# Mixture-of-experts kernel: which of GpSimd's weight-split units stand ahead of the next tile's gather and scatter

## The chip, the cores and the metric

One core of a Trainium2 chip runs the kernel. The time is device time in microseconds, the median of several runs. Engines are named as the profile names them: PE (TensorE) with its weight loads PEld, DVE (VectorE), ACT (ScalarE), POOL (GpSimd), SP (SyncE).

## The reference

An image block of 8 x 16 x 16 positions with 256 channels goes through axial attention (rows and columns) with a residual, and then through a mixture of 8 experts, of which each of the 2048 tokens uses two. All of it is float32:

```python
probs = jax.nn.softmax(jnp.einsum('td,ed->te', xt, gate_w), axis=-1)
expert_weights, expert_indices = jax.lax.top_k(probs, 2)
expert_weights = expert_weights / expert_weights.sum(-1, keepdims=True)
x1 = jax.nn.silu(jnp.einsum('ti,eoi->teo', xt, w1))
x3 = jnp.einsum('ti,eoi->teo', xt, w3)
expert_outs = jnp.einsum('teo,eio->tei', x1 * x3, w2)
...
out = jnp.einsum('tai,ta->ti', sel, expert_weights)      # sel: the two chosen experts' rows
t = t + out
```

Each expert has w1 and w3 of 1024 x 256 and w2 of 256 x 1024.

## The kernel before

A first phase (to about 105 us) does the attention; a short second one sorts the tokens by expert into tiles of 128 slots; the third, from about 124 us to the end, runs the experts. Only the third is touched.

**Experts and tiles.** `experts` is called once by each engine with that engine's own `tile` function, so each engine walks the same list: 8 experts, each with at least 4 tiles, 36 tiles here. Every expert but the last first has three tiles written out (PREP = 3, `nth` 0 to 2; tiles 0, 1 and 2 below), then a hardware loop over the rest (`nth` is None). While an expert runs, the next one's weights are prepared in these three tiles. There are two sets of prepared weights; experts use them in turn (`par` 0 for the first, third, ... expert, called even below; 1 for the others, odd).

**Preparing weights.** Matrices are split into a high and a low part, in fp32r, and each product is three matmuls (hi x hi, hi x lo, lo x hi). The 12 units of an expert (0 to 3 from w1, 4 to 7 from w3, 8 to 11 from w2) each pass through three engines:

- DVE transposes the unit from `raw` into one of four buffers `wT` (`prep_unit`, L1038), and first waits until the low part of the unit four before is done (`prep_lo >= n + 1 - len(wT)`), as that unit's buffer is used again.
- ACT copies it to the high part (L677).
- POOL subtracts, which gives the low part (`prep_lo_unit`, L384, which waits for ACT).

In each of the three tiles, DVE, ACT and POOL each do four units. The `raw` buffers are filled by SP with the weights of the expert after next, as soon as their four units are transposed (L415).

**One tile on PE** does, for each quarter q of the 1024 hidden columns, `up` (x times w1 and w3), `hidden_t` (transposes), and `down` (times w2), in an order written by hand; `tokens(j + 1)` transposes the gathered rows of the next tile ahead of `down` of quarter 1. ACT applies silu (L695) and copies high parts (L699); DVE multiplies (`hidden`, L1013), makes low parts (`hidden_lo`, L1017) and weights the result into `y_sb` (`weighted`, L1024). `down` of a quarter waits for `hidden_lo` of that quarter.

**One tile on DVE**, in order: two units, `hidden` 0, `weighted` of the tile before, a unit, `hidden` 1, `hidden_lo` 0, `hidden` 2, the fourth unit, `hidden_lo` 1, `hidden_lo` 2, `hidden` 3, `tokens_lo`, `hidden_lo` 3.

**One tile on POOL**, in order: wait until PE has transposed the rows of this tile, then `gather(j + 1)` (L561 copies the column of indices, L557 is the indirect DMA into `xg`); `scatter(j - 1, j)` (L569, L573; it waits for `y_sb` and adds it to the output in DRAM); then the four split units of this tile.

Of the kernel before, what the change touches and what calls it, by code (L numbers as in the profile page):

```python
# [31 lines left out]
PREP = 3  # L32
# [9 lines left out]
QC = QW // P  # L42
IC = I // P
UNITS = 12
BLK = 32
QUART = P // BLK
SPAN = 64
# [52 lines left out]
def build(nc, x, Wq, bq, Wk, bk, Wv, bv, Wo, bo, sigma, gate_w, w1, w2, w3, out):  # L100
# [4 lines left out]
    with ctx:  # L105
        def sb(name, shape, dt=F32, stack=ctx):
            return stack.enter_context(nc.sbuf_tensor(name, shape, dt))
# [153 lines left out]
        wT = [sb(f"wT{n}", [P, 512]) for n in range(4)]  # L261
# [78 lines left out]
        def experts(eng, tile, packed=False, prep=True):  # L340

            def one(e, par, first=False, more=True):
                low = 0 if first else TILES_MIN
                if packed:
                    span = eng.value_load(tile_span[0:1, bass.ds(e, 1)], min_val=TILES_MIN * SPAN, max_val=SPAN * SPAN - 1)
                    begin, end = span % SPAN, span // SPAN
                else:  # L350
                    begin = eng.value_load(tile_bound[0:1, bass.ds(e, 1)], min_val=low, max_val=TILES_MAX - TILES_MIN)
                    end = eng.value_load(tile_bound[0:1, bass.ds(e + 1, 1)], min_val=TILES_MIN, max_val=TILES_MAX)
                peeled = PREP if more and prep else 1
                for n in range(peeled):
                    tile(begin + n, e, par, n, first and n == 0, more)
                with eng.Fori(begin + peeled, end) as j:
                    tile(j, e, par)

            one(0, 0, first=True)
            with eng.Fori(0, E // 2 - 1) as pair:  # L360
                one(pair * 2 + 1, 1)
                one(pair * 2 + 2, 0)
            one(E - 1, 1, more=False)

        def prep_src(u, banks):

            src = banks[u % len(banks)]
            return src[:] if u >= 8 else src[:].rearrange("p (q w) -> p q w", w=QW)

        def prep_dst(u, w13, w2T):  # L370

            if u >= 8:
                return w2T[:, 2 * (u - 8):2 * (u - 8) + 2, :].rearrange("p c d -> p (c d)")
            which, k, h = u // 4, u // 2 % 2, u % 2
            return w13[:, k, 2 * h:2 * h + 2, which, :]

        def units_of(nth, e, more):

            each = UNITS // PREP
            return [((e + 1) * UNITS + u, u) for u in range(nth * each, (nth + 1) * each)] if more else []  # L380

        def prep_lo_unit(eng, ns, n, u, par, banks):
            eng.wait_ge(prep_hi, n + 1)
            ns.tensor_tensor(prep_dst(u, w13_lo[par], w2T_lo[par]), prep_src(u, banks),  # L384
                             prep_dst(u, w13_hi[par], w2T_hi[par]).bitcast(F32), ALU.subtract).then_inc(prep_lo, 1)
# [5 lines left out]
        def _(sp):  # L391
# [14 lines left out]
            def load_raw(e):  # L406


                for n, w in enumerate((w1, w3, w2)):
                    sp.wait_ge(prep_t, (e - 1) * UNITS + (n + 1) * UNITS // 3)  # L410
                    width = (I if n == 2 else D) // QUART
                    for a in range(QUART):
                        src = w[bass.ds(e, 1), :, a * width:(a + 1) * width].rearrange("e (b r) d -> r (e b) d", r=BLK)
                        dst = raw[n][a * BLK:(a + 1) * BLK, :].rearrange("r (b d) -> r b d", d=width)
                        sp.dma_start(dst, src).then_inc(raw_in[n], 16)  # L415
# [24 lines left out]
        def _(pool):  # L440
# [119 lines left out]
            def gather(j):  # L560
                nc.gpsimd.tensor_copy(gather_idx[:], slot_row[:, bass.ds(j, 1)]).then_inc(gather_idx_set, 1)  # L561
                pool.wait_ge(gather_idx_set, j)
                gather_rows(gather_idx[:, 0:1])

            def scatter(j, nth):

                pool.wait_ge(scattered, nth * 16)
                apart(pool)
                nc.gpsimd.tensor_copy(scatter_idx[:], slot_row[:, bass.ds(j, 1)]).then_inc(scatter_idx_set, 1)  # L569
                pool.wait_ge(scatter_idx_set, nth)  # L570
                pool.wait_ge(y_ready, nth + 1)
                apart(pool)
                pool.indirect_dma_start(out=out, out_offset=bass.IndirectOffsetOnAxis(ap=scatter_idx[:, 0:1], axis=0),  # L573
                                        in_=y_sb[:], in_offset=None, compute_op=ALU.add).then_inc(scattered, 16)

            def tile(j, e, par, nth=None, first=False, more=False):
                pool.wait_ge(xg_t, j + 1)
                gather(j + 1)
                if not first:
                    scatter(j - 1, j)  # L580
                for n, u in units_of(nth, e, more):
                    prep_lo_unit(pool, nc.gpsimd, n, u, 1 - par, wT)

            gather_rows(slot_row[:, 0:1])
            experts(pool, tile)
# [7 lines left out]
        def _(act):  # L593
# [76 lines left out]
            def first_hi(a, b):  # L670

                for u in range(a, b):
                    prep_hi_unit(u, u, 0, FT)
# [7 lines left out]

            first_hi(8, UNITS)
            act.wait_ge(second_ready, 1)
# [18 lines left out]
            def tile(j, e, par, nth=None, first=False, more=False):  # L702
                units = iter(units_of(nth, e, more))

                def unit():
                    for n, u in units:
                        prep_hi_unit(n, u, 1 - par, wT)
                        break

                silu(j, 0)  # L710
                unit()
                unit()
                silu(j, 1)
                hidden_hi(j, 0)
                silu(j, 2)
                unit()
                hidden_hi(j, 1)
                hidden_hi(j, 2)
                silu(j, 3)
                tokens_hi(j + 1)  # L720
                hidden_hi(j, 3)
                unit()
# [6 lines left out]
        def _(dve):  # L729
# [196 lines left out]
            def first_lo(a, b):  # L926

                for u in range(a, b):
                    prep_lo_unit(dve, nc.vector, u, u, 0, FT)
# [96 lines left out]
            def prep_unit(n, u, e):  # L1026
# [4 lines left out]
                if u >= 8:  # L1031
                    c = 2 * (u - 8)
                    src = raw[2][:].rearrange("p (b c s) -> p c b s", c=IC, s=BLK)[:, c:c + 2]
                else:
                    k, c = u // 2 % 2, u % 2 * 4
                    src = raw[u // 4][:].rearrange("p (b c s k) -> p k c b s", b=QUART, c=IC, k=KC)[:, k, c:c + 4]
                dst = wT[u % len(wT)][:].rearrange("p (x y s) -> p x y s", x=src.shape[1], s=BLK)
                nc.vector.transpose(dst, src).then_inc(prep_t, 1)  # L1038

            def tile(j, e, par, nth=None, first=False, more=False):  # L1040
                units = iter(units_of(nth, e, more))

                def unit():
                    for n, u in units:
                        prep_unit(n, u, e + 1)
                        break

                unit()
                unit()
                hidden(j, 0)  # L1050
                if not first:
                    weighted(j)
                unit()
                hidden(j, 1)
                hidden_lo(j, 0)
                hidden(j, 2)
                unit()
                hidden_lo(j, 1)
                hidden_lo(j, 2)
                hidden(j, 3)  # L1060
                tokens_lo(j + 1)
                hidden_lo(j, 3)
# [5 lines left out]
            ch.link(nc.vector.tensor_tensor(slot_gate[:], GB[:, 2 * TCOLS:3 * TCOLS], slot_gate[:], ALU.add))  # L1068
            first_lo(10, UNITS)
            experts(dve, tile)  # L1070
# [4 lines left out]
        def _(pe):  # L1075
# [72 lines left out]
            def first_t(a, b):  # L1148

                for u in range(a, b):  # L1150
                    if u % 4 == 0:
                        pe.wait_ge(first_in[u // 4], 16)
                    if u >= len(FT):
                        pe.wait_ge(prep_lo, u + 1 - len(FT))
                    for n in range(4):
                        if u >= 8:
                            c, dc = 2 * (u - 8) + n // 2, n % 2
                            src = raw[2][:, dc * I + c:(dc + 1) * I:IC]
                        else:
                            k, c = u // 2 % 2, u % 2 * 4 + n  # L1160
                            src = raw[u // 4][:, c * D + k:(c + 1) * D:KC]
                        ins = transpose(FT[u % len(FT)][:, n * P:(n + 1) * P], src)
                    ins.then_inc(prep_t, 1)
# [11 lines left out]
            def step(i, par, lags):  # L1175
# [75 lines left out]
                if lags == OLDEST:  # L1251
                    first_t(8, UNITS)

# [121 lines left out]
```

## Time and profile before

| | |
|---|---|
| median of 3 runs | 490.55 us (490.13 to 492.16) |
| profiled execution, its own time | 490.37 us |
| its span | 488.6 us |
| PE busy | 452.0 us (93%) |
| DVE / ACT / POOL busy | 296.1 / 208.5 / 276.5 us |

The span is what the profiler recorded from the first instruction to the last; the profiled execution's own time is 1.8 us longer. A row of a timeline gives the start, the length, the engine, the line, the operation and what it reads and writes; in brackets stands how long the engine was idle before it and what ended that. Where an engine works without a gap, records of neighbours overlap.

### The profile page before, as it was taken

The numbers are of one execution on the slowest core, as the hardware profiler recorded it, in microseconds if no ns is written. First come the engines' busy times: TensorE is split into PE (matmuls) and PEld (weight loads), VectorE is DVE, ScalarE is ACT, GpSimd is POOL, SyncE is SP. The second block draws the span as 40 slices with busy tenths as digits, with TensorE's granted clock in tenths as the row PEclk, the third lists the DMA queues.
The fourth block names the chain that finished last, engine by engine and source line by source line (L and its number), as shares of the span: only waits on it lengthen the run. The fifth ranks groups of instructions, "written<-read, shape, count | busy, mean of one in ns | idle before, by whom it ended". The sixth has DMA issues, their size and how long they took to land.

```text
span 488.6 us, 10067 instructions
## 1 busy us (share of the span) xinstructions
PE 452.0 (93%) x2879; PEld 397.5 (81%) x2880; DVE 296.1 (61%) x833; ACT 208.5 (43%) x560; POOL 276.5 (57%) x323
## 2 busy tenths in 40 slices
PE   4988999878999999999999999999999999999990
PEld 3987999766788788888878888888888888888870
DVE  3799999889674566566456645664664466344430
ACT  1246455540364455455345534553553355323320
POOL 7275875211477488378528853884686268623221
PEclk8699999869999999999999999999999999999996
DMA  7802121198186278268416841683575112111110
GB/s 234 316 1 67 50 79 48 67 165 145 44 142 130 35 138 164 41 109 151 87 21 108 146 90 21 110 158 76 104 113 117 32 21 27 35 25 24 30 21 11
DMA packets 81288, 42.77 MB, mean 88 GB/s; under 512 B 60808, under 2 KB 79120, under 8 KB 81008
## 3 DMA queue, kind: packets, MB, share of 16 engines
q1 hardware_dynamic: 73728, 32.64, 31.3%
q0 software_dynamic: 7088, 9.84, 12.0%
q8 instruction: 10, 0.16, 0.1%
q14 instruction: 14, 0.11, 0.1%
q10 hardware_dynamic: 448, 0.01, 0.1%
HBM read 33.30 MB, written 9.18 MB: 87 GB/s over the span
## 4 chain that ended last, share of the span: by engine, by line
PE 74%; DVE 17%; issue 3%; DMA 2%; DVEq 1%; POOL 1%; ACT 0%; SPq 0%; POOLq 0%
PE bank L1081 65%; PE bank L1078 9%; DMA wo_sb<-in_L_conv_Wo_dram 2%; DVE st L735 2%; DVE x_sb L863 1%; DVE s_col L835 1%; DVE qT_lo L889 1%; DVE p_col L882 1%; DVE v_lo L895 1%; DVE pT_lo L808 1%; DVE gates1h L996 1%; DVE bank L845 1%; DVE p_ratio L878 1%; DVE mv L738 1%; DVE lanes1h L981 1%
## 5 line engine op out<-in xcount | busy, mean ns | idle before, releaser
L1081 PE MATMUL bank<-w_hi,xgT_hi 128*128 128x512 f32 x288 | 122.8, 426 | 4.2 <-issue 4.0
L1081 PE MATMUL bank<-w_lo,xgT_hi 128*128 128x512 f32 x288 | 114.0, 396 | 0.0
L1081 PE MATMUL bank<-w_hi,xgT_lo 128*128 128x512 f32 x288 | 113.4, 394 | 0.0
L1013 DVE TENSOR_TENSOR hid<-bank,gated 128x256 f32<-128x256 f32 x144 | 60.1, 418 | 79.8 <-ACT gated L695 79.8
L695 ACT ACTIVATE gated<-bank 128x256 f32<-128x256 f32 x144 | 55.4, 384 | 114.3 <-PE bank L1081 114.1
L573 POOL DMA_INDIRECT out_dram<-y_sb,scatter_idx x36 | 58.0, 1612 | 75.0 <-DVE y_sb L1024 56.9
L1017 DVE TENSOR_TENSOR hT_lo<-bank,hT_hi 128x256 fp32r<-128x256 f32 x144 | 59.8, 415 | 66.8 <-ACT hT_hi L699 66.8
L1081 PE MATMUL bank<-w2T_hi,hT_hi 128*128 128x256 f32 x288 | 87.0, 302 | 0.9 <-DVE hT_lo L1017 0.9
L699 ACT ACTIVATE hT_hi<-bank 128x256 fp32r<-128x256 f32 x144 | 55.0, 382 | 75.4 <-PE bank L1078 75.4
L384 POOL TENSOR_TENSOR w_lo<-wT,w_hi 128x512 fp32r<-128x512 f32 x56 | 78.4, 1712 | 10.6 <-ACT w_hi L677 10.6
L1081 PE MATMUL bank<-w2T_lo,hT_hi 128*128 128x256 f32 x288 | 80.9, 281 | 0.0
L1081 PE MATMUL bank<-w2T_hi,hT_lo 128*128 128x256 f32 x288 | 80.9, 281 | 0.0
L1081 PEld LDWEIGHTS bank<-w_hi,xgT_lo 128*128 128x128 f32 x288 | 54.0, 188 | 12.7
L1081 PEld LDWEIGHTS bank<-w_hi,xgT_hi 128*128 128x128 f32 x288 | 54.4, 189 | 11.3 <-issue 6.1
L1038 DVE STREAM_TRANSPOSE wT<-raw 128x512 f32<-128x512 f32 x84 | 56.7, 695 | 10.0 <-issue 9.6
L1081 PEld LDWEIGHTS bank<-w_lo,xgT_hi 128*128 128x128 f32 x288 | 54.6, 190 | 4.7
L1081 PEld LDWEIGHTS bank<-w2T_hi,hT_hi 128*128 128x128 f32 x288 | 54.7, 190 | 2.7 <-DVE hT_lo L1017 1.2
L1078 PE MATMUL bank<-ident,hid 128*128 128x128 f32 x288 | 55.0, 273 | 1.0 <-DVE hid L1013 0.9
L1081 PEld LDWEIGHTS bank<-w2T_lo,hT_hi 128*128 128x128 f32 x288 | 54.7, 190 | 1.5
L1081 PEld LDWEIGHTS bank<-w2T_hi,hT_lo 128*128 128x128 f32 x288 | 54.5, 189 | 0.0
L557 POOL DMA_INDIRECT xg<-normed_tokens,gather_idx x36 | 36.5, 1015 | 28.9 <-POOL gather_idx L561 28.9
L1078 PEld LDWEIGHTS bank<-ident,hid 128*128 128x128 f32 x288 | 38.8, 140 | 16.4 <-DVE hid L1013 2.4
(215 smaller groups left out, 726.3 us busy)
## 6 DMA issues: line engine op xcount, KB each, us to landing
raw<-in_L_ffn_w_dram SPq DMA_DIRECT2D x84, 256.0 KB, 5.2
raw<-in_L_ffn_w_dram SPq DMA_DIRECT2D x3, 1024.0 KB, 13.3
out_dram<-x_sb SPq DMA_DIRECT2D x8, 256.0 KB, 2.1
normed_tokens<-xn SPq DMA_DIRECT2D x8, 256.0 KB, 2.1
x_sb<-in_x_dram SPq DMA_DIRECT2D x2, 512.0 KB, 6.1
x_sb<-in_x_dram SPq DMA_DIRECT2D x1, 1024.0 KB, 11.6
xg<-normed_tokens,gather_idx POOLq DMA_INDIRECT x36
out_dram<-y_sb,scatter_idx POOLq DMA_INDIRECT x36, 3.9
```

Source lines behind the costliest of these rows:

```text
L384: ns.tensor_tensor(prep_dst(u, w13_lo[par], w2T_lo[par]), prep_src(u, banks), prep_dst(u, w13_hi[par], w2T_hi[par]).bitcast(F32), ALU.subt ...
L557: pool.indirect_dma_start(out=xg[:], out_offset=None, in_=xn2_dram, in_offset=bass.IndirectOffsetOnAxis(ap=idx, axis=0)).then_inc(gathered ...
L573: pool.indirect_dma_start(out=out, out_offset=bass.IndirectOffsetOnAxis(ap=scatter_idx[:, 0:1], axis=0), in_=y_sb[:], in_offset=None, comp ...
L695: nc.scalar.activation(gated[q % 2][:], UP[q % 2][:, 0:QW], ACT.Silu).then_inc(silu_ready, 1)
L699: nc.scalar.activation(hT_hi[q][:], HT[q % 2][:, 0:QW].rearrange("p (c t) -> p c t", c=QC), ACT.Copy).then_inc(hT_hi_ready, 1)
L735: ins = nc.vector.bn_stats(st[:, t, :], src(t))
L738: ins = nc.vector.bn_aggr(mv[:, t, :], st[:, t, :])
L1013: nc.vector.tensor_tensor(hid[q % 2][:], UP[q % 2][:, QW:2 * QW], gated[q % 2][:], ALU.mult).then_inc(hid_ready, 1)
L1017: nc.vector.tensor_tensor(hT_lo[q][:], HT[q % 2][:, 0:QW].rearrange("p (c t) -> p c t", c=QC), hT_hi[q][:].bitcast(F32), ALU.subtract).the ...
L1038: nc.vector.transpose(dst, src).then_inc(prep_t, 1)
L1078: return nc.tensor.transpose(ps, src, ident[0:n, 0:n])
L1081: return nc.tensor.matmul(ps, lhsT, rhs, start=start, stop=stop)
```

## The change

The 12 units, their engines and their order stay. What changes is after which gather and scatter GpSimd does two of them: tile 0 now has units 0 to 2, tile 1 units 3 to 6, and tile 2 units 7 to 11, instead of 4 each. VectorE and ScalarE keep four units in each tile.

```diff
--- before.py
+++ after.py
@@ -42,6 +42,7 @@
 QC = QW // P
 IC = I // P
 UNITS = 12
+EACH = UNITS // PREP
 BLK = 32
 QUART = P // BLK
 SPAN = 64
@@ -376,8 +377,11 @@
 
         def units_of(nth, e, more):
 
-            each = UNITS // PREP
-            return [((e + 1) * UNITS + u, u) for u in range(nth * each, (nth + 1) * each)] if more else []
+            return all_units(e, more)[nth * EACH:(nth + 1) * EACH] if more else []
+
+        def all_units(e, more):
+
+            return [((e + 1) * UNITS + u, u) for u in range(UNITS)] if more else []
 
         def prep_lo_unit(eng, ns, n, u, par, banks):
             eng.wait_ge(prep_hi, n + 1)
@@ -578,8 +582,11 @@
                 gather(j + 1)
                 if not first:
                     scatter(j - 1, j)
-                for n, u in units_of(nth, e, more):
-                    prep_lo_unit(pool, nc.gpsimd, n, u, 1 - par, wT)
+                if nth is not None:
+                    begin = nth * EACH - (nth > 0)
+                    end = (nth + 1) * EACH - (nth < PREP - 1)
+                    for n, u in all_units(e, more)[begin:end]:
+                        prep_lo_unit(pool, nc.gpsimd, n, u, 1 - par, wT)
 
             gather_rows(slot_row[:, 0:1])
             experts(pool, tile)
```

GpSimd at the border of tiles 0 and 1 in an expert of the odd set (it prepares set 0: `w13_lo0`, and the numbers of `wT` are the units modulo 4), before; the first row is unit 3 and the last one unit 4:

```order
L384 TENSOR_TENSOR w13_lo0<-wT3,w13_hi0 128x2x256 [waits prep_hi]
L577 REGISTER_ALU
L561 ISA [waits xg_t]
L561 COPY gather_idx<-slot_row 128x1
L557 DMA xg<-normed_tokens,gather_idx 128x256 [waits gather_idx_set]
L567 REGISTER_ALU
L569 ISA [waits scattered]
L569 COPY scatter_idx<-slot_row 128x1
L573 DMA out_dram<-y_sb,scatter_idx 2176x256 [waits scatter_idx_set,y_ready]
L383 REGISTER_ALU
L384 TENSOR_TENSOR w13_lo0<-wT0,w13_hi0 128x2x256 [waits prep_hi]
```

The same place now, from unit 2 to unit 3 (four lines are added above, so line numbers are four higher):

```order
L388 TENSOR_TENSOR w13_lo0<-wT2,w13_hi0 128x2x256 [waits prep_hi]
L581 REGISTER_ALU
L565 ISA [waits xg_t]
L565 COPY gather_idx<-slot_row 128x1
L561 DMA xg<-normed_tokens,gather_idx 128x256 [waits gather_idx_set]
L571 REGISTER_ALU
L573 ISA [waits scattered]
L573 COPY scatter_idx<-slot_row 128x1
L577 DMA out_dram<-y_sb,scatter_idx 2176x256 [waits scatter_idx_set,y_ready]
L387 REGISTER_ALU
L388 TENSOR_TENSOR w13_lo0<-wT3,w13_hi0 128x2x256 [waits prep_hi]
```

Unit 3 moved from ahead of the wait on `xg_t`, the gather and the scatter to behind them; it now stands behind the wait on `y_ready`.

GpSimd at the border of tiles 1 and 2 of the same expert, before; first unit 7, last unit 8:

```order
L384 TENSOR_TENSOR w13_lo0<-wT3,w13_hi0 128x2x256 [waits prep_hi]
L577 REGISTER_ALU
L561 ISA [waits xg_t]
L561 COPY gather_idx<-slot_row 128x1
L557 DMA xg<-normed_tokens,gather_idx 128x256 [waits gather_idx_set]
L567 REGISTER_ALU
L569 COPY scatter_idx<-slot_row 128x1 [waits scattered]
L573 DMA out_dram<-y_sb,scatter_idx 2176x256 [waits scatter_idx_set,y_ready]
L383 REGISTER_ALU
L384 TENSOR_TENSOR w2T_lo0<-wT0,w2T_hi0 128x512 [waits prep_hi]
```

The same place now, from unit 6 to unit 7:

```order
L388 TENSOR_TENSOR w13_lo0<-wT2,w13_hi0 128x2x256 [waits prep_hi]
L581 REGISTER_ALU
L565 ISA [waits xg_t]
L565 COPY gather_idx<-slot_row 128x1
L561 DMA xg<-normed_tokens,gather_idx 128x256 [waits gather_idx_set]
L571 REGISTER_ALU
L573 COPY scatter_idx<-slot_row 128x1 [waits scattered]
L577 DMA out_dram<-y_sb,scatter_idx 2176x256 [waits scatter_idx_set,y_ready]
L387 REGISTER_ALU
L388 TENSOR_TENSOR w13_lo0<-wT3,w13_hi0 128x2x256 [waits prep_hi]
```

Unit 7 moved in the same way.

VectorE in tile 1 of an expert, which is the same before and after; the transpose into `wT3` is unit 7, and the one into `wT2` unit 6:

```order
L1038 STREAM_TRANSPOSE wT2<-raw3 128x512 [waits prep_lo]
L1011 REGISTER_ALU
L1013 TENSOR_TENSOR hid1<-bank1,gated1 128x256 [waits hid_t,silu_ready]
L1017 TENSOR_TENSOR hT_lo0<-bank2,hT_hi0 128x256 [waits hT_hi_ready]
L1011 REGISTER_ALU
L1013 TENSOR_TENSOR hid0<-bank0,gated0 128x256 [waits hid_t,silu_ready]
L1038 STREAM_TRANSPOSE wT3<-raw3 128x512 [waits prep_lo]
L1017 TENSOR_TENSOR hT_lo1<-bank3,hT_hi1 128x256 [waits hT_hi_ready]
```

The transpose of unit 7 waits for `prep_lo`, that is for unit 3 on GpSimd, and `hidden_lo` of quarter 1 (`hT_lo1`) stands right behind it.

## Rows read from the trace of the kernel before

**Rows 1.** Chain by engine; experts' stretch: busy us of PE, PEld, DVE, ACT, POOL; then clock.

```profile
PE 74%; DVE 17%; issue 3%; DMA 2%; DVEq 1%; POOL 1%; ACT 0%; SPq 0%; POOLq 0%
...
124.00:474.00 350.00, 344.84 (x2080) 299.00 (x2080) 193.05 (x448) 157.00 (x407) 211.97 (x226) 1.00 0.45 81
```

**Rows 2.** TensorE's waits, 115 to 490 us (total, times, longest); its timeline at one expert's start.

```profile
PE bank L1081 <- issue: 4.0, 7, 0.9
...
202.73 0.49 PE L1081 MATMUL bank<-w_hi,xgT_hi 128*128 128x512 f32 x1 [0.45 <-issue]
```

**Rows 3.** GpSimd's timeline, second expert: start us, us, instruction [idle before <-releaser].

```profile
169.43 4.34 POOL L384 TENSOR_TENSOR w_lo<-wT,w_hi 128x512 fp32r<-128x512 f32 x3
174.52 1.30 POOL L384 TENSOR_TENSOR w_lo<-wT,w_hi 128x512 fp32r<-128x512 f32 x1 [0.74 <-ACT w_hi L677]
...
176.75 1.02 POOL L557 DMA_INDIRECT xg<-normed_tokens,gather_idx  x1 [0.81 <-POOL gather_idx L561]
...
178.83 1.61 POOL L573 DMA_INDIRECT out_dram<-y_sb,scatter_idx  x1 [0.86 <-POOL scatter_idx L569]
...
179.89 1.88 POOL L384 TENSOR_TENSOR w_lo<-wT,w_hi 128x512 fp32r<-128x512 f32 x1
...
179.89 5.62 POOL L384 TENSOR_TENSOR w_lo<-wT,w_hi 128x512 fp32r<-128x512 f32 x4
...
189.57 5.61 POOL L384 TENSOR_TENSOR w2T_lo<-wT,w2T_hi 128x512 fp32r<-128x512 f32 x4
```

**Rows 4.** VectorE's timeline, tiles 1 and 2 of the second expert.

```profile
175.85 0.48 DVE L1024 TENSOR_SCALAR y_sb<-bank,slot_gate 128x256 f32<-128x256 f32 x1
...
179.44 0.70 DVE L1038 STREAM_TRANSPOSE wT<-raw 128x512 f32<-128x512 f32 x1
180.07 0.38 DVE L1017 TENSOR_TENSOR hT_lo<-bank,hT_hi 128x256 fp32r<-128x256 f32 x1
...
185.44 0.48 DVE L1024 TENSOR_SCALAR y_sb<-bank,slot_gate 128x256 f32<-128x256 f32 x1
```

**Rows 5.** TensorE's weight loads, tiles 1 and 2 of the second expert.

```profile
181.17 0.20 PEld L1081 LDWEIGHTS bank<-w2T_hi,hT_hi 128*128 128x128 f32 x1
...
190.41 0.44 PEld L1078 LDWEIGHTS bank<-ident,xg 128*128 128x128 f32 x2
190.76 0.20 PEld L1081 LDWEIGHTS bank<-w2T_hi,hT_hi 128*128 128x128 f32 x1
```

**Rows 6.** Hand-overs between engines, timelines of GpSimd, VectorE and TensorE.

```profile
24.29 1.04 POOL L470 TENSOR_TENSOR xn<-x_sb,mv 128x512 f32<-128x512 f32 x1 [0.20 <-POOL rstd L458]
...
98.48 0.71 POOL L500 TENSOR_TENSOR rstd<-ve,half 128x2 f32<-128x2 f32 x1
...
99.29 0.74 DVE L814 TENSOR_SCALAR xn<-x_sb,mv,rstd 128x256 f32<-128x256 f32 x2 [0.88 <-POOL rstd L500]
...
167.08 0.46 DVE L1024 TENSOR_SCALAR y_sb<-bank,slot_gate 128x256 f32<-128x256 f32 x1
...
168.37 1.59 POOL L573 DMA_INDIRECT out_dram<-y_sb,scatter_idx  x1 [4.86 <-DVE y_sb L1024]
...
474.96 0.42 DVE L1017 TENSOR_TENSOR hT_lo<-bank,hT_hi 128x256 fp32r<-128x256 f32 x1 [1.11 <-ACT hT_hi L699]
...
475.44 0.19 PEld L1081 LDWEIGHTS bank<-w2T_hi,hT_hi 128*128 128x128 f32 x1 [1.17 <-DVE hT_lo L1017]
```

**Rows 7.** Third expert: GpSimd tile 0, VectorE tile 1, TensorE's weight load tile 2.

```profile
208.34 4.36 POOL L384 TENSOR_TENSOR w_lo<-wT,w_hi 128x512 fp32r<-128x512 f32 x3
...
214.80 0.48 DVE L1024 TENSOR_SCALAR y_sb<-bank,slot_gate 128x256 f32<-128x256 f32 x1
...
229.54 0.20 PEld L1081 LDWEIGHTS bank<-w2T_hi,hT_hi 128*128 128x128 f32 x1
```

**Rows 8.** GpSimd's scatters, from issue to landing.

```profile
DMA to landing us min/median/max: 3.7/3.9/5.4
```

**Rows 9.** One microsecond inside a weight load; last columns: clock, DMA share, GB/s.

```profile
172.00:173.00 1.00, 1.00 (x11) 1.00 (x10) 0.76 (x2) 0.33 (x2) 1.00 (x2) 1.00 0.98 225
```

## The prediction

> **What bounds the kernel now.** I read the chain that ended last first: TensorE holds 74% of it and no other engine over 17% [rows 1]. Then the stretch of the experts, 124 to 474 us: TensorE is busy 344.84 of 350 us, so 5.2 us is all that any reordering there could give back [rows 1]. Of those, 4.0 us are seven gaps for which the profile names no releaser, one at the start of each expert after the first [rows 2]. In this stretch TensorE runs at the full granted clock, 1.00 [rows 1], its 2.4 GHz level. No wait of TensorE on a gather, or on a split unit of GpSimd, stands in its list of waits. So the question is not what GpSimd saves, but whether its work, put later, becomes something that TensorE waits for.
>
> Then GpSimd in one expert (the second, weights in the odd set) [rows 3]. In its first tile it does units 0 to 2 back to back (169.43 + 4.34 = 173.77), is idle until ScalarE has unit 3 (0.74 us), ends unit 3 at 174.52 + 1.30 = 175.82, and issues the gather at 176.75 and the scatter at 178.83. Units 4 to 7 follow from 179.89. The change puts unit 3 between that scatter and unit 4, and unit 7 likewise a tile later.
>
> **Who is behind it.** The four wT buffers make a ring. VectorE's transpose of unit 7 (last of tile 1) overwrites what unit 3 reads and so waits for unit 3; that of unit 11 (last of tile 2) waits for unit 7. Behind that transpose, in order, stands hidden_lo of quarter 1, and for it waits TensorE's down of quarter 1. In the trace the transpose runs at 179.44, hidden_lo ends at 180.07 + 0.38 = 180.45 [rows 4], TensorE loads the operand at 181.17 [rows 5]: 0.72 us of slack. Unit 3 was done 3.6 us before the transpose; that cover is what the change spends.
>
> **Tile 1, worked out (odd expert).** Instructions stay the same in number; only order moves. A gather starts 0.93 us after the unit ahead of it ends (175.82 to 176.75), a scatter 2.08 us after the gather, the next unit's record 1.06 us after the scatter's, and ends 1.88 us later, then one each 1.25 us ((5.62 - 1.88) / 3) [rows 3]. Without unit 3 the gather starts at 173.77 + 0.93 = 174.70, so 2.05 us earlier than before; the scatter could start at 176.78. But it waits for y_sb, which ends at 175.85 + 0.48 = 176.33 [rows 4], and from y_sb to a scatter that waited for it pass 0.83 us (167.08 + 0.46 to 168.37) [rows 6]: it starts at 177.16. Unit 3 then ends at 177.16 + 1.06 + 1.88 = 180.10.
>
> From a GpSimd result to a VectorE instruction waiting for it, the one such place took 0.10 us (98.48 + 0.71 to 99.29) [rows 6]. So the transpose of unit 7 starts at 180.20, 0.76 us late. From a transpose's start to hidden_lo's end are 1.01 us (179.44 to 180.45) [rows 4]; from hidden_lo to a waiting TensorE 0.06 us (474.96 + 0.42 to 475.44) [rows 6]. The operand is there at 181.27 for a load that stood at 181.17: TensorE stalls 0.10 us.
>
> **Tile 2.** Unit 6 ends at 180.10 + 3 x 1.25 = 183.85, the gather starts at 184.78, the scatter at 186.86 (y_sb would allow 185.44 + 0.48 + 0.83 = 186.75, so GpSimd's own chain decides), unit 7 ends at 189.80, the transpose of unit 11 starts at 189.90, and the operand is ready 1.07 us later, 190.97, for a load at 190.76 [rows 5]: 0.21 us late. This contains the 0.10 of tile 1: GpSimd's chain from unit 3 on isn't pushed back by TensorE's first stall. So an odd expert costs 0.21 us.
>
> **Even experts.** With the other weight set a tile is some 0.1 us shorter, so GpSimd comes later against it. Third expert: units 0 to 2 end at 208.34 + 4.36 = 212.70, which alone would put the scatter at 215.71; y_sb gives 214.80 + 0.48 + 0.83 = 216.11 [rows 7]. Unit 3 ends at 219.05, unit 6 at 222.80, gather 223.73, scatter 225.81, unit 7 ends at 228.75, the operand is ready at 228.75 + 0.10 + 1.07 = 229.92, for a load at 229.54: 0.38 us.
>
> **Sum.** Seven experts prepare a next one: four even (the first too, whose first tile only has no scatter), three odd: 4 x 0.38 + 3 x 0.21 = 2.15 us. If a unit behind a scatter rather takes the 1.30 us of the lone unit from the scatter's end (178.83 + 1.61 + 1.30 = 181.74, not 181.77) [rows 3], each end comes 0.03 earlier, twice: 4 x 0.32 + 3 x 0.15 = 1.73 us. I take the middle, 1.9 us. The profiled execution took 490.37 us, beside the median of 490.55; 490.4 + 1.9 = 492.3 us.
>
> The hand-over from unit to transpose does not occur in this trace, as unit 3 is always early. From below it is 0.06 us (VectorE to TensorE), from above the 0.20 us that a GpSimd instruction waited for the one ahead of it (at 24.29) [rows 6]; I take 0.10, the row with the same two engines. Over seven experts these ends move the sum by -0.3 and +0.7 us.
>
> What I cost at nothing: the last unit, whose input from ScalarE comes last anyway; before it ends at 189.57 + 5.61 = 195.18 [rows 3], while the next expert starts at 202.73 [rows 2], so some 7 us cover it. The loads of the next weights start behind those transposes, under 1 us later, and are wanted an expert later. The earlier gathers now run in the middle of a weight load (225 GB/s at 172 to 173 us) [rows 9]. From the issue in tile 2, 184.78, to the load of down, which the transposes of the gathered rows stand just ahead of (190.41) [rows 5], are 5.6 us; the slowest scatter of the kernel took 5.4 us to land, the median one 3.9 [rows 8]. If that cover went, TensorE would wait for rows in the same tiles.
>
> **One thing decides whether there is a stall at all:** when GpSimd's unit 3 counts as done. In the rows units overlap: the first of four lasts 1.88 us though the next ends only 1.25 us after it [rows 3]. If its semaphore came 1.25 us after its record begins, 0.6 us earlier than its record's end, both stalls would be gone (0.21 and 0.38 are less) and the sum 0. The Trainium skill (GPSIMD Engine Reference, section 2.1 Instruction dispatch) says that the completion gates whatever waits on the semaphore but does not hold back the next Pool instruction; by it the release comes at the record's end, and the sum is the 1.9 us above. No row here shows a waiter on an overlapped unit.
>
> **Rivals.**
> - *Hidden after all.* The release comes early, or VectorE's own order has slack that I miss; the list of waits stays as it is: 490.4 us. For it: the slack used up is only 0.1 to 0.4 us beyond the margin. Against it: every hand-over in rows 6 comes after the record's end.
> - *Slower beyond 0.5%.* The same wait, with a dearer hand-over: at 0.20 us instead of 0.10 the sum is 1.9 + 0.7 = 2.6, so 493.0 us, at the upper end of the unit's length 493.2. It decides from 0.08 us more per expert (2.45 - 1.9 over seven).
> - *Faster.* The gaps at the experts' starts were waits for split units and vanish: 490.4 - 4.0 = 486.4 us. Against it: the last unit ends 7 us ahead of such a start [rows 2, 3], so they are loop and register work.
> - *The gather becomes late* in the weight loads: a landing 1 us longer than the slowest scatter would cost 0.8 us in seven tiles, some 5 us on top, 497 us. Nothing but the timing of the two speaks for it.
>
> **How the numbers follow.** About 0.5% (2.45 us) is what a measurement here can tell from no change. Chances: the small stall as worked out, inside that bound, 0.57; hidden 0.22; slower beyond it 0.16 (the dearer hand-over 0.14, the gather 0.02); faster 0.05. Faster 0.05, same 0.79, slower 0.16. The range takes in hidden with a little below for the spread of runs, and the dear hand-over: 489.9 to 493.6.
>
> **What would show it.** In the new profile VectorE's transpose should be listed as waiting for GpSimd's split unit, some 14 times, 0.7 to 1.0 us each; gathers in tiles 1 and 2 some 2 us earlier; unit 3's 0.7 us wait for ScalarE gone; TensorE's list should have a new line, waiting for hT_lo, about 0.1 to 0.4 us each. I am wrong if that line is missing (hidden), if it is over 0.4 us each, or if TensorE waits for gathered rows or the gaps at the experts' starts shrink.

## The result: 0.54% slower, and the profile after

The changed kernel's median is 493.5 us (490.41 to 494.94, 20 runs), that of before, run beside it, 489.25 us (488.32 to 493.22, 20 runs). The ratio of their means is 1.0054, 95% interval 1.0032 to 1.0075; the medians lie further apart, as in both kernels the times fall into two groups some 3.5 us from each other, and the later one holds 11 of the 20 changed runs but 5 of the 20 of before. In the profiles this difference stands ahead of the experts (last section); the experts, which the change touches, take the same time in both profiles of a kernel within 0.15 us.

So I measure the experts alone, by two rows of the timeline of weight loads: the first load for the transposes of gathered rows (ahead of tile 0) and the last. Before:

```profile
122.69 0.32 PEld L1078 LDWEIGHTS bank<-ident,xg 128*128 128x128 f32 x2
...
472.23 0.20 PEld L1078 LDWEIGHTS bank<-ident,xg 128*128 128x128 f32 x1
```

With the change (its lines are 4 higher on GpSimd, 7 higher on the other engines):

```profile
123.82 0.31 PEld L1085 LDWEIGHTS bank<-ident,xg 128*128 128x128 f32 x2
...
474.96 0.20 PEld L1085 LDWEIGHTS bank<-ident,xg 128*128 128x128 f32 x1
```

The experts' stretch was 472.23 - 122.69 = 349.54 us and is 474.96 - 123.82 = 351.14 us: 1.60 us longer. The last load stands 2.73 us later than before; the other 1.13 us of that lie ahead of the stretch.

VectorE's list of waits (total us, times, longest) has a line that wasn't there: the transposes wait for GpSimd's split units.

```profile
DVE wT L1045 <- POOL w_lo L388: 9.4, 14, 0.8
```

TensorE's list, in the stretch 115 to 495 us, has the gaps of [rows 2] unchanged and nothing new; its only wait on hT_lo there is 0.9 us, once, which the list of before has too:

```profile
PE bank L1088 <- issue: 4.0, 7, 0.9
...
PE bank L1088 <- DVE hT_lo L1024: 0.9, 1, 0.9
```

GpSimd's waits for ScalarE's high parts (7.6 of the 10.6 us of before stood ahead of unit 3) are gone but for the first expert's start, and a short one ahead of unit 11 is new:

```profile
POOL w_lo L388 <- ACT w_hi L684: 3.0, 2, 2.5
...
POOL w2T_lo L388 <- ACT w2T_hi L684: 2.2, 7, 0.3
```

GpSimd in the second expert; to compare with [rows 3], take off 1.53 us, by which the stretch stands later up to here (the load of gathered rows in tile 0 is at 172.76, before at 171.23):

```profile
170.97 4.33 POOL L388 TENSOR_TENSOR w_lo<-wT,w_hi 128x512 fp32r<-128x512 f32 x3
...
176.23 1.02 POOL L561 DMA_INDIRECT xg<-normed_tokens,gather_idx  x1 [0.81 <-POOL gather_idx L565]
...
178.69 1.61 POOL L577 DMA_INDIRECT out_dram<-y_sb,scatter_idx  x1 [1.25 <-DVE y_sb L1031]
...
179.75 1.88 POOL L388 TENSOR_TENSOR w_lo<-wT,w_hi 128x512 fp32r<-128x512 f32 x1
...
186.28 1.02 POOL L561 DMA_INDIRECT xg<-normed_tokens,gather_idx  x1 [0.80 <-POOL gather_idx L565]
...
188.37 1.61 POOL L577 DMA_INDIRECT out_dram<-y_sb,scatter_idx  x1 [0.86 <-POOL scatter_idx L573]
189.43 1.88 POOL L388 TENSOR_TENSOR w_lo<-wT,w_hi 128x512 fp32r<-128x512 f32 x1
```

The gather of tile 1 is at 176.23 - 1.53 = 174.70 on the scale of before, the scatter at 177.16, and the record of unit 3 (the first of four) ends at 179.75 + 1.88 - 1.53 = 180.10. VectorE beside [rows 4]:

```profile
177.38 0.48 DVE L1031 TENSOR_SCALAR y_sb<-bank,slot_gate 128x256 f32<-128x256 f32 x1
...
181.67 0.71 DVE L1045 STREAM_TRANSPOSE wT<-raw 128x512 f32<-128x512 f32 x1 [0.60 <-POOL w_lo L388]
182.30 0.72 DVE L1024 TENSOR_TENSOR hT_lo<-bank,hT_hi 128x256 fp32r<-128x256 f32 x2
...
191.34 0.71 DVE L1045 STREAM_TRANSPOSE wT<-raw 128x512 f32<-128x512 f32 x1 [0.65 <-POOL w_lo L388]
```

Unit 3 ends at 181.63, and the transpose of unit 7 starts 0.04 us later, at 181.67; unit 7 ends at 191.31, and that of unit 11 starts at 191.34. TensorE's weight loads, beside [rows 5]: in each pair first the load for the gathered rows, then the first load of down of quarter 1.

```profile
182.36 0.44 PEld L1085 LDWEIGHTS bank<-ident,xg 128*128 128x128 f32 x2
182.74 0.19 PEld L1088 LDWEIGHTS bank<-w2T_hi,hT_hi 128*128 128x128 f32 x1
...
191.98 0.44 PEld L1085 LDWEIGHTS bank<-ident,xg 128*128 128x128 f32 x2
192.41 0.19 PEld L1088 LDWEIGHTS bank<-w2T_hi,hT_hi 128*128 128x128 f32 x1
```

Before, the second came 0.35 us after the first (190.41 to 190.76). Now it comes 0.38 us after it in tile 1 and 0.43 in tile 2: stalls of 0.03 and 0.08 us. In the third expert, beside [rows 7]:

```profile
221.33 0.42 PEld L1085 LDWEIGHTS bank<-ident,xg 128*128 128x128 f32 x2
221.78 0.19 PEld L1088 LDWEIGHTS bank<-w2T_hi,hT_hi 128*128 128x128 f32 x1
...
230.94 0.42 PEld L1085 LDWEIGHTS bank<-ident,xg 128*128 128x128 f32 x2
231.47 0.19 PEld L1088 LDWEIGHTS bank<-w2T_hi,hT_hi 128*128 128x128 f32 x1
```

0.45 and 0.53 us, where the even experts before had 0.34: 0.11 and 0.19. Taken over all 36 tiles, this distance is longer in exactly 14, tiles 1 and 2 of the seven experts that prepare a next one, and by 1.66 us in all: 0.43 in the first expert, 0.11 to 0.13 in each odd one, 0.28 to 0.30 in each other even one. That accounts for all of the 1.60 us. Why the list of waits doesn't show it: the record of the matmul ahead still runs when the late one starts, so TensorE has no idle time in the records, and a stall is seen only in the distance between starts.

### The profile page after: what moved, and what is told of

The parts are those of the page before. It is cut to its first block, busy times and chain, and to the rows that moved or that the text cites. A ratio compares the mean times of both kernels' runs of the same rounds, so it can differ in the third digit from the quotient of the medians.

```text
span 491.3 us, 10067 instructions
## 1 busy us (share of the span) xinstructions
PE 454.2 (92%) x2879; PEld 399.4 (81%) x2880; DVE 295.1 (60%) x833; ACT 208.4 (42%) x560; POOL 276.2 (56%) x323
## 4 chain that ended last, share of the span: by engine, by line
PE 74%; DVE 17%; issue 4%; DMA 2%; DVEq 1%; POOL 1%; ACT 1%; SPq 0%; POOLq 0%
PE bank L1088 65%; PE bank L1085 9%; DVE st L742 2%; DMA wo_sb<-in_L_conv_Wo_dram 2%; DVE x_sb L870 1%; DVE s_col L842 1%; DVE qT_lo L896 1%; DVE p_col L889 1%; DVE v_lo L902 1%; DVE pT_lo L815 1%; DVE gates1h L1003 1%; DVE bank L852 1%; DVE p_ratio L885 1%; DVE w_lo L388 1%; DVE xnT_lo L785 1%
## 5 line engine op out<-in xcount | busy, mean ns | idle before, releaser
L1024 DVE TENSOR_TENSOR hT_lo<-bank,hT_hi 128x256 fp32r<-128x256 f32 x144 | 58.5, 414 | 61.4 <-ACT hT_hi L706 61.4
L388 POOL TENSOR_TENSOR w_lo<-wT,w_hi 128x512 fp32r<-128x512 f32 x56 | 82.3, 1836 | 3.0 <-ACT w_hi L684 3.0
```

The lines of the kernel that those rows point to most:

```text
L1024: nc.vector.tensor_tensor(hT_lo[q][:], HT[q % 2][:, 0:QW].rearrange("p (c t) -> p c t", c=QC), hT_hi[q][:].bitcast(F32), ALU.subtract).the ...
```

## The experiments

Theory R: the two late units hold VectorE's transposes through the ring of four buffers, and these hold hidden_lo and down. Rival G: the gathers, which now run into the weight loads, or GpSimd's order itself, cost the time. Rival P: it arises ahead of the experts.

**Six wT buffers instead of four**, with the change otherwise as it is. A transpose then waits for a unit six back, which is long done.

```diff
-        wT = [sb(f"wT{n}", [P, 512]) for n in range(4)]
+        wT = [sb(f"wT{n}", [P, 512]) for n in range(6)]
```

> The change, with six wT buffers instead of four, so that the transpose of unit 7 overwrites what unit 1 read, and that of unit 11 what unit 5 read. Measure of the experts' stretch: from the first load of gathered rows on TensorE to the last, 349.54 us before and 351.14 us with the change (1.60 longer). Theory R (the ring: the late units hold VectorE's transposes, and these hold hidden_lo and down): no VectorE wait on GpSimd is left, the stretch is 349.5 us, and the median is that of before within 0.2%. Rival G (the gathers, issued 1.5 to 2 us earlier into the weight loads, or the changed order on GpSimd itself, cost the time): the gathers are as early as in the change, so the stretch stays at 351.1 us and the median 0.3 to 0.5% above before. Rival P (the difference arises ahead of the experts): the stretch differs by less than 0.3 us from either, and the time to the first gather decides.

Ratio to before 0.9991 (0.9961 to 1.0022). The first and the last load of gathered rows:

```profile
121.24 0.32 PEld L1085 LDWEIGHTS bank<-ident,xg 128*128 128x128 f32 x2
...
470.82 0.20 PEld L1085 LDWEIGHTS bank<-ident,xg 128*128 128x128 f32 x1
```

Stretch 349.58 us, no wait of VectorE on GpSimd. The whole cost is gone with the ring's wait, with gathers and scatters where the change put them.

**The held-back unit between gather and scatter.** Tiles 1 and 2 do gather, one unit, scatter, the other units.

```diff
                 gather(j + 1)
+                ahead = 1 if nth else 0
+                for n, u in units[:ahead]:
+                    prep_lo_unit(pool, nc.gpsimd, n, u, 1 - par, wT)
                 if not first:
                     scatter(j - 1, j)
...
+                for n, u in units[ahead:]:
+                    prep_lo_unit(pool, nc.gpsimd, n, u, 1 - par, wT)
```

> The change, but in tiles 1 and 2 the held-back unit (3, 7) stands behind the gather and ahead of the scatter. Theory R: unit 3 ends near 177 us on the scale of before's second expert, ahead of the transpose at 179.4, so no VectorE wait on GpSimd, stretch 349.5 us, median as before within 0.2%. Rival G: the gathers are as early as in the change, stretch 351.1 us, 0.3 to 0.5% above before.

Ratio 1.0008 (0.9976 to 1.0040). The first and the last load of gathered rows:

```profile
121.46 0.31 PEld L1090 LDWEIGHTS bank<-ident,xg 128*128 128x128 f32 x2
...
471.11 0.20 PEld L1090 LDWEIGHTS bank<-ident,xg 128*128 128x128 f32 x1
```

Stretch 349.65 us. Being behind the gather costs nothing; it is the scatter (in tile 1 with its wait on y_sb) that makes the unit late. Together with the run before, this ends rival G for the change as it was made.

**Only unit 7 moved** (4, 3 and 5 units in the three tiles).

```diff
-                    begin = nth * EACH - (nth > 0)
-                    end = (nth + 1) * EACH - (nth < PREP - 1)
+                    begin = nth * EACH - (nth == 2)
+                    end = (nth + 1) * EACH - (nth == 1)
```

> Only unit 7 is moved: GpSimd does units 0 to 3 in tile 0, 4 to 6 in tile 1, 7 to 11 in tile 2. Theory R: half the edit costs more than the whole, since GpSimd's chain in tile 1 starts as late as before (from 179.89 instead of 177.16 for unit 3) and unit 7 still comes behind it: unit 6 ends at 184.27, the scatter starts at 187.28, unit 7 ends at 190.22, the operand of down is ready at 191.33 for a load at 190.76: 0.57 us for an odd expert, about 0.75 for an even one, 4.7 us in all; stretch 354.3 us, about 1% above before, seven VectorE waits of about 1.2 us. Rival G: one early gather of two, so half the cost, stretch 350.3 us.

Ratio 1.0095 (1.0062 to 1.0129): half of the edit costs three times as much in the stretch (4.74 us against 1.60). VectorE's wait, and the two loads:

```profile
DVE wT L1045 <- POOL w_lo L388: 8.5, 7, 1.4
```

```profile
121.48 0.32 PEld L1085 LDWEIGHTS bank<-ident,xg 128*128 128x128 f32 x2
...
475.76 0.20 PEld L1085 LDWEIGHTS bank<-ident,xg 128*128 128x128 f32 x1
```

Stretch 354.28 us against the 354.3 of theory R, and seven waits of 1.2 us. The distance between the two loads is longer in tile 2 of the seven experts alone, by 0.53 to 0.83 us each and 4.63 us in all. Stalls of this length reach TensorE's list:

```profile
PE bank L1088 <- DVE hT_lo L1024: 3.6, 8, 0.9
```

Seven waits and 2.7 us more than before, so even here the list holds little over half of the 4.63 us. In the whole change moving unit 3 starts GpSimd's chain in tile 1 earlier, and that pays back part of what moving unit 7 costs.

**Only unit 3 moved** (3, 5 and 4 units).

```diff
-                    begin = nth * EACH - (nth > 0)
-                    end = (nth + 1) * EACH - (nth < PREP - 1)
+                    begin = nth * EACH - (nth == 1)
+                    end = (nth + 1) * EACH - (nth == 0)
```

> Only unit 3 is moved: GpSimd does units 0 to 2 in tile 0, 3 to 7 in tile 1, 8 to 11 in tile 2. Theory R: only the stall of tile 1 is left (0.02 us in an odd expert, 0.12 to 0.18 in an even one): 0.6 us in all, stretch 350.1 us, seven VectorE waits of 0.6 us, median within 0.3% of before. Rival G: half the cost of the change, 0.8 us, stretch 350.3 us; this run alone can't tell the two apart, with the one of unit 7 it does.

Ratio 1.0015 (0.9985 to 1.0045), which tells neither theory from no change; the wait and the stretch do better:

```profile
DVE wT L1045 <- POOL w_lo L388: 4.5, 7, 0.8
```

```profile
121.47 0.32 PEld L1085 LDWEIGHTS bank<-ident,xg 128*128 128x128 f32 x2
...
471.70 0.20 PEld L1085 LDWEIGHTS bank<-ident,xg 128*128 128x128 f32 x1
```

350.23 us, seven waits of 0.64 us. Theory R had 350.1, the rival 350.3: the stretch alone leaves it undecided, as was expected of it. The distances decide it for R: they are longer in tile 1 of the seven experts alone, by 0.03 us in an odd expert (R had 0.02), 0.10 to 0.11 in an even one (R had 0.12 to 0.18) and 0.23 in the first, 0.64 us in all.

**VectorE's fourth transpose moved behind hidden_lo 1 and 2**, GpSimd as in the change.

```diff
                 hidden(j, 2)
-                unit()
                 hidden_lo(j, 1)
                 hidden_lo(j, 2)
+                unit()
                 hidden(j, 3)
                 tokens_lo(j + 1)
```

> The change, with VectorE's fourth transpose of a tile moved behind hidden_lo of quarters 1 and 2. GpSimd keeps the order of the change. Theory R: the late unit no longer stands ahead of the hidden_lo that down waits for, and on the scale of before's second expert the transpose comes near 181.4 us, after unit 3's end at 180.1, so it doesn't wait either; hidden of quarter 3 starts some 0.3 us later with 0.2 us to spare. Stretch 349.5 to 349.8 us, median as before within 0.2%. If the lateness of GpSimd reached TensorE in another way than through this transpose, the stretch stays at 351.1 us.

Ratio 1.0044 (1.0015 to 1.0074), and the stretch is no shorter:

```profile
121.24 0.32 PEld L1085 LDWEIGHTS bank<-ident,xg 128*128 128x128 f32 x2
...
472.90 0.20 PEld L1085 LDWEIGHTS bank<-ident,xg 128*128 128x128 f32 x1
```

351.66 us. This expectation failed. VectorE no longer waits for GpSimd, and down of quarter 1 is on time in all tiles. But at the end of the tile TensorE is late instead. Its weight loads of the last transposes and of the next tile's first matmul, first from tile 0 to 1, then from tile 1 to 2 of the second expert:

```profile
171.94 0.24 PEld L1085 LDWEIGHTS bank<-ident,hid 128*128 128x128 f32 x2
172.15 0.19 PEld L1088 LDWEIGHTS bank<-w_hi,xgT_hi 128*128 128x128 f32 x1
...
181.54 0.24 PEld L1085 LDWEIGHTS bank<-ident,hid 128*128 128x128 f32 x2
181.89 0.19 PEld L1088 LDWEIGHTS bank<-w_hi,xgT_hi 128*128 128x128 f32 x1
```

The second load of each pair comes 0.21 us after the first where tile 0 ends, and 0.35 us where tile 1 does. The transpose delays hidden of quarter 3 in all three tiles, but only tiles 1 and later end with the branch of the hardware loop on TensorE: its call of `experts` has `prep=False`, so for it tile 0 alone is written out, not three tiles as for the other engines. Two records of TensorE's queue at the end of tile 1, the branch and the wait behind it (count: length in ns, start):

```profile
L357 PEldq COMPARE_BRANCH  x1: 229/229/229, 181.4 to 181.4; - x1
...
L1304 PEldq FUSED_REGOPS  x1: 37/37/37, 181.8 to 181.8; - x1
```

Hidden 3 ends at 180.84 + 0.38 = 181.22; the branch follows it, and the load comes 0.67 us after that end. In the kernel before it comes 0.72 us after (182.10 to 182.82), but there hidden 3 ends 0.51 us ahead of the load for the transposes (182.61), here only 0.32 us ahead (181.54), and the branch no longer hides. At the end of tile 0 the lead is as short, but there is no branch record, and the load is on time. The next tile's first matmul also waits for tokens_lo; that ends at 181.15 + 0.41 = 181.56, before the queue gets there. A kernel without the branch was not run.

**VectorE's fourth transpose moved further**, behind hidden 3 and tokens_lo.

```diff
                 hidden(j, 2)
-                unit()
                 hidden_lo(j, 1)
                 hidden_lo(j, 2)
                 hidden(j, 3)
                 tokens_lo(j + 1)
+                unit()
```

> The change, with VectorE's fourth transpose behind hidden of quarter 3 and tokens_lo, that is in the 1.1 us in which VectorE waits for ScalarE ahead of hidden_lo of quarter 3. In the run before (the transpose behind hidden_lo 2) no instruction waited for GpSimd any more, yet the stretch was 351.66 us. Theory R with a second place of the same kind: there the transpose, 0.6 us long, stood ahead of hidden 3, TensorE's last transposes of the tile wait for that, and what follows them is the loop's branch, so TensorE's next tile starts 0.1 us late in tiles 1 and 2 only, the two that end with a branch back. With hidden 3 and tokens_lo ahead of it, nothing on TensorE's way is late: stretch 349.5 to 349.7 us, time as before within 0.2%. Rival: what costs in these tiles is GpSimd's order itself and not what VectorE does later: stretch 351 us or more again.

Ratio 1.0005 (0.9976 to 1.0034). The two loads:

```profile
124.77 0.32 PEld L1085 LDWEIGHTS bank<-ident,xg 128*128 128x128 f32 x2
...
475.07 0.20 PEld L1085 LDWEIGHTS bank<-ident,xg 128*128 128x128 f32 x1
```

350.30 us: most of it is gone, but not the 349.5 to 349.7 that were expected. Most of the remaining 0.76 us goes with a new line among the waits of TensorE's weight loads, for gathered rows:

```profile
PEld bank L1085 <- DMA xg<-normed_tokens,gather_idx: 1.3, 4, 0.5
```

The wait is in four tiles of the first four experts, the longest in tile 2 of the first. Rival G is real after all, in this version: the later transposes release the DMA loads of the next weights later, and the gather falls into them. One of the four is tile 3 of the second expert: the last piece of these loads is issued at 196.67 us here and the tile's gather at 198.43, 1.76 us behind it; with the change it was 4.00 us (193.58 to 197.58). How long gathers took from issue to landing (min, median, max), in the kernel before, run once more:

```profile
DMA to landing us min/median/max: 2.7/2.8/3.4
```

With the change:

```profile
DMA to landing us min/median/max: 2.7/2.8/5.7
```

And here:

```profile
DMA to landing us min/median/max: 2.7/2.9/5.9
```

The slowest gather went from 3.4 to 5.7 us with the change and to 5.9 here. The Trainium skill (Trainium Kernel Development and Optimization, Key Constraints) says that transfers issued from the queues of SP, ACT and POOL run on the same 16 DMA engines and interleave; the landings agree, which grow from 3.4 us at most to 5.9 where gathers fall into the loads of the next weights.

**The changed kernel again, and the kernel before again**, unchanged, for the spread.

> The changed kernel once more. Theory R: stretch 351.1 us within 0.1, so 1.6 us (0.33%) over before in the experts; what its time differs by beyond that lies ahead of the experts (the first load of gathered rows on TensorE stood at 122.69 us in the profile of before, at 123.82 with the change, and at 121.2 to 121.5 in the four experiments) and has no fixed sign. If the change itself made the part ahead of the experts longer, the first load stands at 123.8 us again.

Ratio 1.0040 (1.0011 to 1.0069), and a profile whose part ahead of the experts is short:

```profile
121.05 0.32 PEld L1085 LDWEIGHTS bank<-ident,xg 128*128 128x128 f32 x2
...
472.32 0.20 PEld L1085 LDWEIGHTS bank<-ident,xg 128*128 128x128 f32 x1
```

Stretch 351.27 us.

> The kernel before once more, for one profile. Theory R: stretch 349.5 us within 0.1, no VectorE wait on GpSimd's split units; the first load of gathered rows stands anywhere between 121 and 124.5 us, and its time less that is 367.7 us within 0.2.

One run, 492.85 us:

```profile
125.17 0.32 PEld L1078 LDWEIGHTS bank<-ident,xg 128*128 128x128 f32 x2
...
474.76 0.20 PEld L1078 LDWEIGHTS bank<-ident,xg 128*128 128x128 f32 x1
```

Stretch 349.59 us. Time less the first load is 492.85 - 125.17 = 367.68 us, as in the first profile (490.37 - 122.69 = 367.68); with the change 490.33 - 121.05 = 369.28. So rival P is right about part of any single difference (1.13 us between the two profiled executions) and wrong as a cause: that part moves by 4 us in one and the same kernel, and in the changed kernel it stood at 121.05 as well as at 123.82.

Of all these none beats the kernel before: the variants without a stall come back to its 349.5 us and not below.

## Why the prediction came out as it did, step by step

- **What bounds the kernel**: held. TensorE is the floor; no variant got under 349.5 us, and the 7.6 us less that GpSimd waits for ScalarE gave nothing.
- **GpSimd's times**: gather 174.70, scatter 177.16, end of unit 3 180.10 were forecast for tile 1 and measured to the hundredth on the scale of before; in tile 2 unit 7 ended at 189.78, forecast 189.80.
- **The hand-over from GpSimd to VectorE** was the mis-sized term. I took 0.10 us from the one place with the same two engines, and 0.06 as the least; it is 0.03 to 0.04. That is 0.06 to 0.07 less in each expert, some 0.45 us in all, so 1.7 us of the 2.15 that the records' lengths gave. The stall: 0.11 instead of 0.21 in an odd expert, 0.30 instead of 0.38 in the third, 0.43 in the first, 1.66 against 1.9 us in all. That 1.9 comes so near is in part luck: I had taken the middle between 2.15 and the 1.73 of a shorter unit behind a scatter, but unit 3 ended at 180.10, as in the 2.15, so the middle made up for half of the hand-over by accident.
- **When a unit counts as done**: the transpose started 0.04 us after the end of unit 3's record, though unit 4 was already running, so the release comes with the record's end. The Trainium skill's rule on completion (GPSIMD Engine Reference, section 2.1 Instruction dispatch), which spoke against the rival "hidden", agrees.
- **VectorE's waits**: 14 were forecast, 0.7 to 1.0 us each; there are 14 of 0.67 us on average, the longest 0.8.
- **A new line in TensorE's list of waits**: this step missed. I named its absence as the sign that nothing was lost. The stalls are there, but under 0.25 us each they vanish beneath the matmul records, and only the starts show them; by my own sign I would have read "hidden" from a kernel that lost 1.6 us. With stalls of 0.53 to 0.83 us (only unit 7 moved) the line is there.
- **The gathers at no cost**: held with the change (no wait on rows). I bounded the landing by the slowest scatter, 5.4 us, against 5.6 to spare in tile 2. The slowest gather took 5.7, over that bound, but in tile 1 of the first expert, issued at 134.92 for a load at 142.65, so 2.0 us early; that of tile 2 of the second expert took 3.9. With the fourth transpose moved further the cover was gone.
- **The time**: 1.6 us in the experts is 0.33%; measured were 0.54% (0.32 to 0.75) and, repeated, 0.40% (0.11 to 0.69). Both intervals hold 0.33%. I gave 0.79 to a difference under 0.5%, and 0.16 to more; the first ratio lies just beyond that line, though not by the dearer hand-over that I had for this case: the hand-over was cheaper. The forecast of 492.3 us started from a median of 490.55, of three runs; beside the changed kernel the median of before was 489.25. The 493.5 us lies within 489.9 to 493.6 by 0.1 us, and that it does is luck: of the 4.25 us between the medians the experts gave 1.6, and the rest lies, as far as the profiles show, in the part ahead of them, for which I had no term.

## What to carry to other kernels

When work is put later on an engine with time to spare, follow its buffers, not its engine: here a ring four deep led from GpSimd to VectorE's order and from there to TensorE, and each step ate a slack that could be read beforehand to 0.1 us. Half of an edit can cost more than the whole, when both halves share one chain. For stalls shorter than a matmul's record, compare the distances between starts tile by tile; the list of waits won't have them.

## What the runs showed that I had not expected

The part ahead of the experts, identical in all these kernels, ends anywhere between 121.05 and 125.17 us. The window 20 to 40 us (columns as in rows 1), first of the kernel before run again, which reached the experts at 125.17, then of the six-buffer variant, which did at 121.24:

```profile
20.00:40.00 20.00, 18.82 (x129) 18.48 (x128) 14.64 (x62) 7.66 (x24) 11.17 (x13) 0.82 0.10 38
```

```profile
20.00:40.00 20.00, 16.59 (x133) 15.81 (x133) 17.50 (x73) 9.68 (x33) 12.12 (x15) 1.00 0.15 54
```

The granted clock is 0.82 in the one, 1.00 in the other: part of the time at the lower of the two levels, while TensorE was busy for 18.82 and 16.59 us of the 20. In the 20 us before that it had been busy for 14.03 and 13.21 us. Over the ten profiles this clock is 0.82 to 0.85 in the three that reached the experts at 123.82 us or later, and 1.00 in the seven that did at 122.69 or earlier. What makes it the one or the other was not tried.
